# Delta stage: values times mode weights on ScalarE instead of GpSimd

### What does this kernel compute?

```python
def step(S, inp):                       # one token
    q_t, k_t, v_t, b_g, b_beta = inp
    S = S * exp(b_g)[..., None, None]
    kv = einsum('mbhk,mbhkv->mbhv', k_t, S)
    dv = (v_t[None] - kv) * b_beta[..., None]
    S = S + k_t[..., :, None] * dv[..., None, :]
    o_t = einsum('mbhk,mbhkv->mbhv', q_t, S)
    return (S, o_t)
...
mode_w = softmax(mode_logits, axis=-1)  # one weight for each head and mode
o = einsum('tmbhv,hm->bthv', ys, mode_w)
```

### Which lines change?

`mode_values` leaves GpSimd's list, where it was one multiply of 128x512 for each lane, and enters ScalarE's list, behind the copies of u and of the state and the scaling of the outputs of m. There it is one `activation` with `Copy` and a scale per partition for each lane and mode: 4 x 8 = 32 instructions of 128x64 in a period. The waits are the same, on the values and on the solve of m; the last of a lane's eight instructions counts up `vm_ready`.

```diff
@@ scalar
+            def mode_values(n, b):
+                act.wait_ge(q["v_copied"], n.n + 1)
+                if n.n > 0:
+                    act.wait_ge(q["t_ps"], 2 * (n.n - 1) + b // 2 + 1)
+                for i in range(M):
+                    own = nc.scalar.activation(w_[b][:, i, :], v_[:, b, :], ACT.Copy, scale=modew[:, b * M + i:b * M + i + 1])
+                own.then_inc(q["vm_ready"], 1)
...
                     if m.full:
                         scale_outputs(m)
+                if n:
+                    for b in range(L):
+                        mode_values(n, b)
                 if n2:
                     if n2.full:
                         for b in range(L):
@@ gpsimd
-            def mode_values(n):
-                pool.wait_ge(q["v_copied"], n.n + 1)
-                for b in range(L):
-                    if n.n > 0:
-                        pool.wait_ge(q["t_ps"], 2 * (n.n - 1) + b // 2 + 1)
-                    nc.gpsimd.tensor_tensor(w_[b][:], times(v_[:, b, :], M), over(modew[:, b * M:(b + 1) * M], DV),
-                                            ALU.mult).then_inc(q["vm_ready"], 1)
-
...
                 if n2:
                     rotate_keys(n2)
-                if n:
-                    mode_values(n)
                 if n2 and n2.full:
                     rotate_queries(n2)
```

### Where does the old version spend its time?

The page is one execution under the profiler, slowest core; times in us unless marked ns, Lnnn a source line. Parts: engine busy times, 40 slices in busy tenths (PEclk is TensorE's granted clock), DMA queues, the critical chain, the costliest instruction groups (busy, mean ns, idle before and its releaser), DMA issues. The chain is left out here.

```text
span 1381.1 us, 44178 instructions; the slowest of 8 cores (1369.8 to 1381.1 us)
## 1 busy us (share of the span) xinstructions
PE 972.4 (70%) x19786; PEld 797.5 (58%) x19786; DVE 1021.9 (74%) x1429; ACT 552.5 (40%) x792; POOL 698.3 (51%) x667
## 2 busy tenths in 40 slices
PE   2352608579669668887968888796878558966884
PEld 1122307468468557767858676785868326843673
DVE  6673398999999999797977989797795265535643
ACT  1353205236326326152633625263344245624561
POOL 4200816626537985955787595678720364017302
PEclk9765556577678576867868676786768777977896
DMA  3001000000000000000000000000000520000000
GB/s 74 0 32 39 8 3 6 4 6 7 4 7 3 6 2 5 8 6 8 5 11 8 5 8 5 9 5 10 9 2 8 159 69 0 1 1 0 1 1 10
DMA packets 42652, 19.19 MB, mean 14 GB/s; under 512 B 32806, under 2 KB 40144, under 8 KB 42464
## 3 DMA queue, kind: packets, MB, share of 16 engines
q1 hardware_dynamic: 41600, 16.01, 4.6%
q10 hardware_dynamic: 864, 0.36, 0.1%
HBM read 12.59 MB, written 3.77 MB: 12 GB/s over the span
## 5 line engine op out<-in xcount | busy, mean ns | idle before, releaser
L1104 POOL TENSOR_TENSOR delta_rotated<-delta_x,cs 128x512 f32<-128x512 f32 x208 | 273.8, 1337 | 241.5 <-ACT delta_x L994 222.4
L1136 POOL TENSOR_TENSOR delta_w<-delta_v,modew 128x512 f32<-128x512 f32 x64 | 87.3, 1393 | 167.9 <-PE ps_chain L870 167.9
L1107 POOL TENSOR_TENSOR delta_kq<-delta_rotated 128x256 f32<-128x256 f32 x208 | 160.9, 795 | 0.0
L801 PE MATMUL ps_wide<-delta_kq 64*64 64x128 f32 (+1 forms) x2048 | 101.9, 370 | 66.0 <-DVE delta_akq L1182 65.6
L801 PEld LDWEIGHTS ps_wide<-delta_kq 64*64 64x64 f32 x2048 | 83.5, 212 | 82.4 <-DVE delta_akq L1182 81.4
L1019 ACT ACTIVATE delta_akq<-delta_invt 32x1024 f32<-32x1024 f32 x64 | 129.1, 2018 | 3.0 <-DVE delta_invt L1266 1.6
L816 PE MATMUL ps_room<-turn,delta_kq 64*64 64x64 f32 x1920 | 49.5, 266 | 94.9 <-DVE delta_kt L1276 80.9
L870 PE MATMUL ps_chain<-delta_w,delta_akq 64*64 64x64 f32 x2048 | 91.9, 272 | 18.4 <-ACT delta_akq L1034 18.4
L870 PEld LDWEIGHTS ps_chain<-delta_w,delta_akq 64*64 64x64 f32 x2048 | 89.7, 186 | 25.7 <-ACT delta_akq L1034 25.7
L816 PEld LDWEIGHTS ps_room<-turn,delta_kq 64*64 64x64 f32 x1920 | 44.8, 177 | 98.1 <-DVE delta_kt L1276 82.5
L1013 ACT ACTIVATE ps_room<-ps_room 128x512 f32<-128x512 f32 x40 | 23.3, 582 | 194.6 <-PE ps_room L786 194.6
(11 more groups left out here) (267 smaller groups left out, 2314.5 us busy)
## 6 DMA issues: line engine op xcount, KB each, us to landing
delta_since<-scratch_rows_s SPq DMA_DIRECT2D x128, 5.0 KB
kept_wqkv<-in_wqkv SPq DMA_DIRECT2D x2, 768.0 KB
wh<-in_Wh SPq DMA_DIRECT2D x10, 128.0 KB, 3.5
scratch_rows_s<-setup_rows SPq DMA_DIRECT2D x2, 640.0 KB
scratch_o_s<-delta_across SPq DMA_DIRECT2D x20, 64.0 KB, 2.4
scratch_gate_s<-setup_gate SPq DMA_DIRECT2D x2, 400.0 KB, 2.7
mix_oin<-scratch_o_s SPq DMA_DIRECT2D x1, 768.0 KB, 8.2
kept_w<-in_w SPq DMA_DIRECT2D x2, 341.0 KB
```

Of the source, the lines that this page charges most:

```text
L801: mm = nc.tensor.matmul(wide_kq[half(r), mode_at(e, g), 0:both, :], of_head[:, 0, :], of_head[:, 0:both, :], start=True, stop=True)
L1104: nc.gpsimd.tensor_tensor(rotated[r][:], x, cs[:, :, 2 * b + r], ALU.mult).then_inc(q["rot_product"], 1)
L1107: nc.gpsimd.tensor_tensor(kq[n.n % 2][:, 2 * b + r, :, j, :], rotated[r][:, 0], rotated[r][:, 1], ALU.add).then_inc(done, 1)
L1136: nc.gpsimd.tensor_tensor(w_[b][:], times(v_[:, b, :], M), over(modew[:, b * M:(b + 1) * M], DV), ALU.mult).then_inc(q["vm_ready"], 1)
```

### What were the times without the change?

| | |
|---|---|
| median of 3 runs | 1384.03 us |
| the profiled execution's own time | 1382.88 us |
| its span | 1381.1 us |
| VectorE (DVE) busy | 1021.9 us (74%) |
| TensorE (PE) busy | 972.4 us (70%) |
| GpSimd (POOL) busy | 698.3 us (51%) |
| ScalarE (ACT) busy | 552.5 us (40%) |
| values times weights, L1136 on POOL | 64 instructions, 87.3 us busy |

### Did it help?

The edit hardly moved the run time (+0.44%).

The changed kernel took 1390.22 us (median of 8 runs, 1388.55 to 1393.02) against 1384.07 us before, measured in the same way: ratio 1.0044, 95% interval [1.0023, 1.0064]. It is slower by 6 us, outside the predicted range. Some executions run about 1% longer, with a lower granted clock on one die; the medians printed here count them, the ratios and intervals leave them out, so a ratio is not the quotient of two medians.

The account below looks back on a forecast made before the run. The prediction took TensorE and ScalarE to set the pace in the ten query periods, with VectorE almost never idle in the six others. It summed 1384 - 4 (less VectorE contention) + 0 = 1380 us, range 1371 to 1388.

Parts of the forecast that it names:

- a gain of 4 us: Whole kernel: less contention for VectorE in six periods without queries, 2.5 to 5 us, and nothing from the query periods.
- about 2 us were forecast: ScalarE, query periods: 32 instructions take 7.5 us of 9.49 us idle before the exponential, with about 2 us to spare.
- that wait stays nearly as long without the multiply: GpSimd, query periods: its 15.74 us wait stays nearly as long; removing the 5.74 us multiply moves rotations forward by little.
- Half to all of 0.85 us: VectorE, six periods without queries: that share of the contention with GpSimd's multiply is won in each, 2.5 to 5 us.
- a pair of large products: VectorE's product pair, periods without queries: 3.21 us where GpSimd's multiply overlaps it, 2.36 us where it runs before it.
- 0.233 forecast: ScalarE, each period: 0.233 us per new instruction, from four output scalings of the same shape in 0.93 us.
- The prediction's way to a slower result: ScalarE, ten query periods: 32 instructions 315 ns apart take 10.1 us, delaying the exponential; 1390 us; slower by over 0.5%: 0.12.

### Why was the prediction wrong?

The changed kernel was slower by 6 us (ratio 1.0044, interval [1.0023, 1.0064]), where 1380 us (range 1371 to 1388) and a gain of 4 us were forecast. The loss has two parts of nearly the same size, and a gain of 6 us in front of them.

**Main cause 1: the last period, +5.8 us.** ScalarE works its list in order. In the last period the 32 new instructions stand ahead of the placing of VectorE's turned inverse, which was ready at 1040.18 us and was taken up at 1046.60. The half chunk is the last one, no other work hides the wait, and the stretch from the second-last output store to the next stage grew from 31.8 to 37.6 us. With the last half chunk's multiply alone put back on GpSimd it was 32.0 us and the kernel took 1.0002 [0.9973, 1.0031] of the time before. The prediction had no term for this period: it read one period from the middle and multiplied. There the instructions do fit, with 1.7 us left where about 2 us were forecast; where the pipeline drains, ScalarE had, in the kernel before, only 1.64 us of idle time in front of the inverse, and the instructions take 7.75 us.

**Main cause 2: the two periods where queries begin, +7.1 us.** The step "that wait stays nearly as long without the multiply, because the query rotation itself must wait for TensorE's read of the state" failed here. It holds in steady state (21.8 us from the key rotations to the query rotations, 21.5 before). But the code waits for that read only from the third half chunk with queries on (`if n.f >= 2`). In the first two nothing stood between the key rotations and the query rotations except the multiply's own wait for the solve. Without it GpSimd ran on, and VectorE's products with two SBUF operands stood still beside it: one of 128x4 took 10.12 us instead of 3.82, and the two inversions 44.7 and 43.0 us instead of 40.5 and 40.2. With the wait alone put back, and no multiply, the kernel took 0.9959 [0.9935, 0.9984] of the time before, 12 us less than the changed kernel by the two ratios, and that product took 1.56 us. So the multiply did harm, and the wait in front of it did good; the change took away both.

**The gain was mis-sized and in another place.** Half to all of 0.85 us in each of six periods without queries, 2.5 to 5 us, was forecast from a pair of large products. The measured gain is 6.1 us, of which 5.0 us lie in the first two inversions. In the first, VectorE's first 128x4 product waited 8.04 us, until GpSimd's key rotations and the multiply behind them were over, and 4.03 us without the multiply, while the pair took 2.36 us both times; this wait had no term in the sum. In the second the pair fell from 3.21 to 2.36 us, as forecast, and the product behind it from 1.30 to 0.96. The next three inversions gave 1.1 us together, as the pair had met the multiply in only one of them, and the sixth is the first of the two that lost.

**The full periods: right in the outcome.** ScalarE's instructions came every 0.242 us (0.233 forecast). The room was thinner than the one period read (9.49 us of idle time) had promised: over eight periods and eight cores it was 6.7 to 10.6 us before, and in 8 of 64 cases nothing was left of it. That cost nothing measurable: the full periods together took 1.0 us less, and with ScalarE's multiply in seven full periods alone the kernel took 1.0000 [0.9978, 1.0023] of the time before. The prediction's way to a slower result, a step of 315 ns that delays the exponentials and gives 1390 us, hit the number by chance and is refuted as a mechanism: 315 ns is the length of one overlapped instruction, not the distance between two.

With both causes removed, the last multiply on GpSimd and the wait for the solve kept, the move to ScalarE gives 0.9930 [0.9901, 0.9959] of the time before. What stays open is why VectorE slips in between two GpSimd instructions in some trains (a 128x4 product of 1.10 us) and in others only at their end (10.12 us); no run here isolates it.

### What carries over to other kernels?

When work moves between engines of a software pipeline, cost it in each kind of period: the first, the ones where a stage joins, the steady one, and the last, where no other work hides an engine's program order. An instruction that leaves an engine takes its waits with it; look up what then runs earlier and whom it meets, since the start of its neighbour may matter more than its own time. And before the price of one short instruction is multiplied by their number, take the distance between starts, not the mean length.

### What did the runs show of the hardware?

A VectorE product with two SBUF operands can be held up by GpSimd far beyond one instruction: 8.04, 4.03 and 10.12 us for 128x4, each ending within 0.03 us of the end of a GpSimd train whose instructions take 0.7 to 1.3 us. The reductions beside it, with one operand, show nothing of the kind: the reduction of 128x4 took 0.16 us in each case. A copy with one operand can be held up: one of 128x256 took 1.40 us beside GpSimd's rotations and 0.38 us without them. GpSimd pays too: a pair of rotation products took 2.50 us alone and 3.48 us beside VectorE's large ones.

The Trainium skill's "SBUF — State Buffer" (Who interferes with whom) says that a VectorE instruction with two SBUF inputs contends with a GpSimd instruction that reads SBUF, and that one with a single input does not unless it runs in a mode that uses both ports, as a copy can; the traces agree, with the products, the reductions and the copy above. The same page (SBUF: two separate sides) says that whichever of the two starts first has the shared pair for the whole instruction and the other blocks. Here the block lasted longer than one instruction: VectorE was kept out over ten further GpSimd instructions in a row, 10.12 us, although each of them ended.
